# A rewrite of the staging of a dynamic convolution: halves of channels by blocks of 128, dynamic weights made by TensorE, no stacked copies, four chunks instead of three

## The diff under test

The halves of an image are now channels 0 to 127 and 128 to 255. The loads of image 0 come in pieces, with the constants on ScalarE's queue. The dynamic weights come from TensorE (`dynamic_weights`) and are evicted to the high part by ScalarE and to the low part by VectorE. The stacked copies and their DMAs are gone: `conv_second` makes the products with rows beyond a pair as 64x64 quarters, two chunks at a time. Chunks are 6 row pairs, and 8, 8, 4, 4 in the last image. GpSimd adds the output bias to X ahead of the units. ScalarE takes the statistics of five halves and part of image 0, and the orders of all lists differ. The diff is cut to its core; most of the removed lines are left out, since the listing above has them.

```diff
-CHUNKS = 3
+FCHUNKS = 3
+CHUNKS = 4
+PAIRS = CHUNKS // 2
+EVEN_CHUNKS = (6, 6, 6, 6)
+LAST_CHUNKS = (8, 8, 4, 4)
-SLOTS = 4
+TURNED = 3
+BEYOND = TURNED * K
+COMBOS = BEYOND + K
+PIECES = ((2, 2, 2), (2, 2, 1, 1))
+ACT_PIECES = (2, 1)
...
-        xd = x.rearrange("n (p t) f -> n p t f", t=HALVES)
+        xd = x.rearrange("n (t p) f -> n p t f", t=HALVES)
...
+        ON_ACT = {(1, 0), (2, 0), (2, 1), (3, 0), (3, 1)}
...
         @block.sync
-            def stack(n):
...
+            for t in range(HALVES):
+                for k in range(len(PIECES[t])):
+                    at = piece_cols(t, k)
+                    sp.dma_start(X[:, 0, t, at], xd[0, :, t, at]).then_inc(loaded0[t][k], 16)
+            for n in range(1, N):
+                for t in range(HALVES):
+                    sp.dma_start(X[:, n, t, :], xd[n, :, t, :]).then_inc(loaded[n][t], 16)
+                    if (n, t) == (1, 0):
+                        sp.dma_start(const[:, first[THIRD]:], consts[:, first[THIRD]:]).then_inc(third_in, 16)
...
         @block.gpsimd
+            def pre_add(n, pair, t):
+                pool.wait_ge(bias_known, 1)
+                pool.wait_ge(f_mm[n], FCHUNKS)
+                pool.wait_ge(maxima[n], MAXIMA[n])
+                r, k = chunk_rows(n, 2 * pair)
+                k += chunk_rows(n, 2 * pair + 1)[1]
+                at = X[:, n, t, PAR * SIDE * r:PAR * SIDE * (r + k)]
+                nc.gpsimd.tensor_scalar(at, at, out_bias[:, t:t + 1], None, ALU.add).then_inc(biased[n], 1)
...
+            weight_bounds()
+            row_weights()
+            tables()
+            f_low(0, 0, 1)
+            f_low(0, 1, 2)
+            for n in range(N):
+                if n > 0:
+                    f_low(n, 0, FCHUNKS)
+                for pair in range(PAIRS):
+                    pre_add_pair(n, pair)
...
         @block.scalar
+            def mean_and_square(src, cols, mean, square, scale_mean, scale_square):
+                nc.scalar.activation(unused[:, 0:cols], src, ACT.Identity, scale=scale_mean, accum_out=mean) \
+                    .then_inc(act_mean, 1)
+                means[0] += 1
+                act.wait_ge(act_mean, means[0])
+                about = shift[:, means[0] % N, 0:1]
+                nc.scalar.activation(about, mean, ACT.Identity, scale=-scale_square).then_inc(act_shift, 1)
+                act.wait_ge(act_shift, means[0])
+                return nc.scalar.activation(unused[:, 0:cols], src, ACT.Square, scale=scale_square, bias=about,
+                                            accum_out=square)
...
+            def half_stats(n, t):
+                if halves:
+                    m = halves[-1]
+                    act.wait_ge(act_stats[m], halves.count(m))
+                else:
+                    act.wait_ge(act_pieces, sum(ACT_PIECES))
+                halves.append(n)
                 act.wait_ge(loaded[n][t], 16)
...
+            def deviations(n):
+                act.wait_ge(means_mm[n], 1)
+                nc.scalar.activation(spread[:, n, :], stat(DEV_AT), ACT.Square).then_inc(spread_ready[n], 1)
+                nc.scalar.activation(negs[:, n, :], stat(NEG_AT), ACT.Identity).then_inc(neg_ready[n], 1)
+            def deviation_root(n):
+                act.wait_ge(pads_zero, 4)
+                act.wait_ge(squares_mm[n], 1)
+                nc.scalar.activation(std[:, n, :], stat(VAR_AT), ACT.Sqrt, scale=-1.0, bias=eps[:]) \
+                    .then_inc(std_ready[n], 1)
...
             def weights_high(n):
...
+                act.wait_ge(dyn_mm[n], 1)
+                nc.scalar.activation(dyn_hi[:, n].rearrange("p (b s) o -> p b (s o)", b=2),
+                                     ps[:, dyn_bank(n):dyn_bank(n) + 2, 0:DYN_COLS], ACT.Relu) \
+                    .then_inc(dyn_hi_ready[n], 1)
+            def y_out(n, pair):
+                act.wait_ge(conv_mm, PAIRS * n + pair + 1)
+                for c in (2 * pair, 2 * pair + 1):
+                    at, cols = chunk_cols(n, c)
+                    nc.scalar.activation(Y[:, n, at], ps[:, CONV_BANK + c % 2, 0:cols], ACT.Identity) \
+                        .then_inc(y_ready, 1)
+            piece_stats(0, 0)
+            piece_stats(0, 1)
+            piece_stats(1, 0)
+            deviations(0)
+            deviation_root(0)
             bias(0)
...
+            f_high(0, 0, 1)
+            f_full(0, 0, 1)
+            f_high(0, 1, 2)
             weights_high(0)
...
+            f_full(0, 1, 2)
+            f_high(0, 2, 3)
+            f_full(0, 2, 3)
+            half_stats(1, 0)
+            deviations(1)
+            deviation_root(1)
+            y_out(0, 0)
             bias(1)
...
             weights_high(1)
+            f_high(1, 0, FCHUNKS)
+            f_full(1, 0, FCHUNKS)
+            half_stats(2, 0)
             y_out(0, 1)
...
+            half_stats(2, 1)
+            deviations(2)
+            deviation_root(2)
             for n in range(1, N):
+                if n < LAST:
+                    bias(n + 1)
                 y_out(n, 0)
                 if n < LAST:
...
+                    weights_high(n + 1)
+                    if n + 2 < N:
+                        half_stats(n + 2, 0)
+                    f_high(n + 1, 0, FCHUNKS)
+                    f_full(n + 1, 0, FCHUNKS)
+                    if n + 2 < N:
+                        half_stats(n + 2, 1)
                 y_out(n, 1)
                 if n + 2 < N:
...
+                    deviations(n + 2)
+                    deviation_root(n + 2)
...
         @block.vector
+            def normalise(n):
+                dve.wait_ge(std_ready[n], 1)
+                root, part_a, part_b, scale = (norm[:, n, q, :] for q in range(4))
+                step(nc.vector.reciprocal(root, std[:, n, :]))
+                step(nc.vector.scalar_tensor_tensor(out=part_a, in0=stat(VAR_AT), scalar=EPS, in1=root,
+                                                    op0=ALU.subtract, op1=ALU.mult))
+                step(nc.vector.scalar_tensor_tensor(out=part_b, in0=part_a, scalar=0.5, in1=root,
+                                                    op0=ALU.mult, op1=ALU.mult))
+                step(nc.vector.scalar_tensor_tensor(out=scale, in0=part_b, scalar=1.5, in1=root,
+                                                    op0=ALU.add, op1=ALU.mult))
+                shape = [P, HALVES, CM]
+                dve.wait_ge(scaled_in, 1)
+                nc.vector.tensor_tensor(wcn_t[:, n], wct[:], scale.unsqueeze(2).to_broadcast(shape), ALU.mult) \
+                    .then_inc(wcn_ready[n], 1)
+            def centre(n):
+                dve.wait_ge(pads_zero, PADS)
+                dve.wait_ge(neg_ready[n], 1)
+                dve.wait_ge(maxima[n], MAXIMA[n])
+                shape = [P, HALVES, 4, MEAN + 1]
+                nc.vector.tensor_tensor(cent[:, n, :, :, 0:MEAN + 1],
+                                        feats[:, n, :, 0:MEAN + 1].unsqueeze(2).to_broadcast(shape),
+                                        negs[:, n, :].unsqueeze(2).unsqueeze(3).to_broadcast(shape), ALU.add) \
+                    .then_inc(cent_ready[n], 1)
...
+            def features(n):
+                dve.wait_ge(feats_mm[n], 1)
+                nc.vector.tensor_scalar(G[:, n, :], ps[:, SMALL_BANK, G_AT:G_AT + CM], 0.0, None, ALU.max) \
+                    .then_inc(G_ready[n], 1)
...
             def weights_low(n):
+                dve.wait_ge(dyn_hi_ready[n], 1)
+                lo, hi = (d[:, n].rearrange("p (b s) o -> p b (s o)", b=2) for d in (dyn_lo, dyn_hi))
+                nc.vector.scalar_tensor_tensor(out=lo, in0=ps[:, dyn_bank(n):dyn_bank(n) + 2, 0:DYN_COLS], scalar=0.0,
+                                               in1=hi, op0=ALU.max, op1=ALU.subtract).then_inc(dyn_lo_ready[n], 1)
...
             def unit(n, c, t):
...
+                dve.wait_ge(biased[n], HALVES * (c // 2) + t + 1)
+                dve.wait_ge(out_mm, made[n, c, t])
+                _, cols = chunk_cols(n, c)
+                rows = X[:, n, t, out_cols(n, c)].rearrange("p (r s w) -> p s r w", s=PAR, w=SIDE)
+                new = ps[:, bank:bank + PAR, 0:cols].rearrange("p s (r w) -> p s r w", w=SIDE)
+                nc.vector.tensor_tensor(rows, new, rows, ALU.add).then_inc(result, 1)
...
         @block.tensor
             def group_means(n):
...
+                pe.wait_ge(second_in, 16)
+                on_act = sum((n, t) in ON_ACT for t in range(HALVES))
+                if on_act:
+                    pe.wait_ge(act_stats[n], on_act)
+                if on_act < HALVES:
+                    pe.wait_ge(joined[n], HALVES - on_act)
+                if n == 1:
+                    pe.wait_ge(bias_known, 1)
+                elif n > 1:
+                    pe.wait_ge(G_ready[n - 1], 1)
+                for lanes in LANES:
+                    nc.tensor.matmul(stat(DEV_AT)[lanes], deviate[lanes, :], feats[lanes, n, :, MEAN],
+                                     start=True, stop=True)
```

(210 more changed lines are left out.)

764 lines of the change are left out of this document (293 added, 471 removed).

## The program it belongs to

```python
xn = _gn(x)                                            # x: 32 x 256 x 48 x 48
f   = relu(einsum('oc,nchw->nohw', Wc, xn) + bc)       # 256 -> 64 channels
gk1 = relu(mean(xn, axis=(2, 3)) @ Wc.T + bc)
g_kern = (gk1[:, :, None] * Wkk + bkk).reshape(N, 64, 3, 3)
xm  = xn.reshape(N, C, 3, 16, 3, 16).max(axis=(3, 5))  # 3x3 block maxima
sk  = relu(einsum('oc,nckl->nokl', Wc, xm) + bc)
dynW = relu(einsum('oj,ncjkl->nockl', Wck, stack([g_kern, sk], axis=2)) + bck)
y   = conv3x3(f, dynW) + b_ad                          # own 64x64x3x3 weights for each image
out = x + einsum('oc,nchw->nohw', Wf, y) + bf          # 64 -> 256 channels
```

## Where the time went without the edit

| | |
|---|---|
| time, median of 3 runs | 117.96 us (117.95 to 118.27) |
| profiled execution, slowest core | span 116.3 us |
| PE busy | 102.3 us (88%), 644 matmuls |
| DVE busy | 73.2 us (63%) |
| ACT busy | 54.7 us (47%) |
| POOL busy | 23.7 us (20%) |
| mean granted TensorE clock, cores 0 to 3 | 0.972, spans 106.6 to 108.7 us |
| mean granted TensorE clock, cores 4 to 7 | 0.833, spans 115.0 to 116.3 us |
| chain that ended last | PE 71%, DVE 11%, DMA 10% |

### One profiled run, no edit

The page is one execution under the profiler, slowest core; times in us unless marked ns, Lnnn a source line. Parts: engine busy times, 40 slices in busy tenths (PEclk is TensorE's granted clock), DMA queues, the critical chain, the costliest instruction groups (busy, mean ns, idle before and its releaser), DMA issues.

```text
span 116.3 us, 1738 instructions; the slowest of 8 cores (106.6 to 116.3 us)
## 1 busy us (share of the span) xinstructions
PE 102.3 (88%) x644; PEld 50.1 (43%) x644; DVE 73.2 (63%) x129; ACT 54.7 (47%) x96; POOL 23.7 (20%) x28
## 2 busy tenths in 40 slices
PE   0799169999998999999999999989999999979940
PEld 0445033455544764454535445426544444334410
DVE  0670878787959998989700969990042707396190
ACT  5005949979939669049999830110861010100100
POOL 8119900001000000000089140003874000000000
PEclk9999955898888888888888888888888888888885
DMA  5999999982398965406604460706137451619545
GB/s 120 178 279 299 348 352 330 336 311 69 102 187 190 285 247 125 114 0 271 269 7 119 119 271 0 276 3 267 27 92 234 155 228 49 271 64 395 217 188 218
DMA packets 6183, 22.12 MB, mean 190 GB/s; under 512 B 672, under 2 KB 928, under 8 KB 5280
## 3 DMA queue, kind: packets, MB, share of 16 engines
q1 hardware_dynamic: 6176, 22.02, 59.2%
HBM read 9.81 MB, written 9.44 MB: 166 GB/s over the span
## 4 chain that ended last, share of the span: by engine, by line
PE 71%; DVE 11%; DMA 10%; issue 2%; ACT 1%; SPq 1%; DVEq 1%
PE ps L876 18%; PE ps L916 16%; PE ps L888 13%; PE ps L839 13%; DMA X<-x 10%; DVE X L689 7%; PE ps L768 5%; PE ps L812 3%; DVE feats L620 1%; DVE strips L604 1%; PE ps L797 1%; PE ps L788 1%; PE ps L832 1%; ACT shares L441 1%; PE ps L799 1%
## 5 line engine op out<-in xcount | busy, mean ns | idle before, releaser
L689 DVE SCALAR_TENSOR_TENSOR X<-ps,out_bias,X 128x384 f32<-128x384 f32 x48 | 26.4, 609 | 23.7 <-PE ps L916 23.7
L916 PE MATMUL ps<-Y,const 64*128 64x384 f32 x96 | 23.3, 600 | 1.4 <-DVE X L689 1.4
L839 PE MATMUL ps<-X,wcn_t 128*64 128x384 f32 x96 | 21.4, 565 | 0.5 <-DVE X L689 0.5
L495 ACT ACTIVATE Y<-ps 128x384 f32<-128x384 f32 x12 | 5.9, 489 | 27.3 <-PE ps L888 27.2
L410 ACT ACTIVATE unused<-X 128x2304 bf16<-128x2304 f32 x6 | 12.7, 2114 | 7.9 <-DMA X<-x 7.9
L620 DVE TENSOR_REDUCE feats<-X 128x6 f32<-128x1536 f32 x8 | 13.8, 1737 | 0.0
L916 PEld LDWEIGHTS ps<-Y,const 64*128 64x128 f32 x96 | 9.3, 215 | 10.4 <-issue 10.4
L768 PE MATMUL ps<-f_hi 128*32 128x448 f16 x48 | 13.5, 441 | 0.0
L419 ACT ACTIVATE unused<-X,shift 128x2304 bf16<-128x2304 f32 x6 | 13.3, 2215 | 0.1
L839 PEld LDWEIGHTS ps<-X,wcn_t 128*64 128x64 f32 x96 | 8.9, 155 | 6.8 <-issue 4.9
L370 POOL TENSOR_TENSOR dyn_b<-const,pooled 128x768 f32<-128x768 f32 x2 | 3.0, 1490 | 42.8 <-DVE pooled L652 42.8
(11 more groups left out here) (91 smaller groups left out, 114.7 us busy)
## 6 DMA issues: line engine op xcount, KB each, us to landing
X<-x SPq DMA_DIRECT2D x7, 1152.0 KB, 13.7
out<-X SPq DMA_DIRECT2D x9, 768.0 KB, 3.9
out<-X SPq DMA_DIRECT2D x6, 384.0 KB, 3.0
X<-x SPq DMA_DIRECT2D x2, 576.0 KB, 10.7
even_stack<-f_hi SPq DMA_DIRECT2D x4, 169.0 KB, 2.7
odd_stack<-f_hi SPq DMA_DIRECT2D x4, 169.0 KB, 2.8
even_stack<-f_lo SPq DMA_DIRECT2D x4, 169.0 KB, 2.6
odd_stack<-f_lo SPq DMA_DIRECT2D x4, 169.0 KB, 2.8
```

The lines of the kernel that those rows point to most:

```text
L495: nc.scalar.activation(Y[:, n, CPIX * c:CPIX * (c + 1)], ps[:, conv_bank(n, c), 0:CPIX], ACT.Identity).then_inc(y_ready, 1)
L689: ins = nc.vector.scalar_tensor_tensor(out=rows, in0=ps[:, bank + q, 0:CPIX].rearrange("p (r w) -> p r w", w=SIDE), scalar=out_bias[:, t:t ...
L839: mm = nc.tensor.matmul(ps[CM * h:CM * (h + 1), F_BANK + c, 0:CPIX], wcn_t[:, n, t, :], rows_of(n, t, c)[:, h], start=(t == 0), stop=(t == ...
L916: nc.tensor.matmul(ps[:, bank + q, 0:CPIX], wft[lanes, t, :], Y[lanes, n, CPIX * c:CPIX * (c + 1)], start=True, stop=True).then_inc(out_mm, 1)
```

## Expected

TensorE was taken to bound the kernel before. Waits about 10 us longer, net of the 5.6 us credit, plus some 2 us fixed work gave 130 to 138 us, or near 123 at full clock; predicted 127, range 118.5 to 137.

## Timing with the edit

New time over old: 1.288, so slower.

The rewritten kernel takes 152.3 us (median of 4 runs, 151.61 to 152.65) against 117.95 us before. The ratio is 1.288, with a 95% interval from 1.282 to 1.294. The profiled execution of the rewritten kernel took 151.61 us and its slowest core has a span of 149.8 us.

The account below looks back on a forecast made before the run.

Parts of the forecast that it names:

- ScalarE takes the statistics behind the evictions of f: ScalarE's order: TensorE idles about 10 us before image 2's means, about 4 us for image 3, about 2 us for image 1.
- What idle time does to the clock: Cores 4 to 7, at 0.833: idle stretches may allow more clock; near 123 us at full clock, otherwise 130 to 138.
- The bias added by GpSimd "off the path": Output bias add on GpSimd: claimed to lie off the path, with no time put on it.
- A credit of 5.6 us for image 2's statistics in the kernel before: TensorE's wait for image 2's statistics chain, 51.09 to 56.68 us: a 5.6 us wait that goes away.
- The start gains about 2 us: Kernel start: about 2 us gained from a smaller last piece of image 0 and fewer warming products on the path.
- TensorE's work: Second products as quarters: up to 4 us less in four images; weight products and smaller chunks return about 1.5 us each image.

## Afterwards

### Why the direction was right and the size was not

The main cause: the rewrite makes TensorE wait for the other engines, and the clock falls to half behind most of the waits. TensorE was idle for 38.9 of 149.8 us, against 14.0 of 116.3 us before, and ran at 0.50 of full speed in four stretches. Its 860 products kept it busy for 110.9 us there, and for 90.0 us on a core that ran the same products at a mean clock of 0.990. Reordering ScalarE and VectorE and giving the bias back to VectorE, with every product and the whole order of TensorE left as they are, took the time from 152.3 to 125.85 us, 26.5 of the 34.3 us lost.

- **ScalarE takes the statistics behind the evictions of f: right.** I had forecast TensorE idle for about 10 us before image 2's means, about 4 us before image 3's and about 2 us before image 1's. They were 6.7 us, with another 2.6 us just ahead for the same evictions, then 3.9 us and 3.1 us. With the statistics of images 2 and 3 moved forward alone, the kernel took 140.6 us instead of 152.3. One such half moved back in the kernel before cost 5.9 us there (123.0 against 117.1).
- **What idle time does to the clock: the step that failed first.** I wrote that the idle stretches might let the slow cores have more clock, and priced the sum at the clock of before (130 to 138 us) or at full clock (123 us). Between the waits the slowest core did have 1.00 where it had 0.81 before. But behind the waits the granted clock fell from 1.00 to 0.50 and stayed there while TensorE worked, for 20 us after the first of them. My sum had no term for half the clock. With TensorE kept busy through the same waits by products of zeros, the mean clock of the profiled execution was 0.967 or more on every core, and the kernel took 142.9 us, 9.4 us less. That is what came back net of the waits that grew as TensorE reached them sooner.
- **The bias added by GpSimd "off the path": wrong, a term put at nothing.** No engine waited for GpSimd's additions, but they held VectorE up. Each addition of 128x1152 took 3.2 us, and a 128x128 multiplication of VectorE took 3.08 us beside them and 0.29 us without them. TensorE waited 3.8 us for its result before the small products that make the bias of image 3's f, and the clock fell there too. With the bias back on VectorE alone the kernel took 142.2 us, 10.1 us less. The Trainium skill, "SBUF — State Buffer", section "Who interferes with whom", states the rule: a VectorE instruction with two inputs in SBUF contends with a GpSimd instruction that reads SBUF; one with at most one input there does not, outside VectorE's two-port performance modes. The trace agrees: held up were only operations with both inputs in SBUF, while the addition of a PSUM tensor to X stayed at 0.76 us and the maxima at 2.5 us a half under the same GpSimd work.
- **A credit of 5.6 us for image 2's statistics in the kernel before: misread.** I took the time from 51.09 to 56.68 us of the chain as an idle TensorE. The chain goes through ScalarE and VectorE there, but TensorE was working on other products. This stretch of the kernel before shows 12.00 us of busy TensorE in 12.00 us (us, busy us and number of instructions of PE, PEld, DVE, ACT, POOL, then PEclk, DMA share, GB/s):

```profile
44.00:56.00 12.00, 12.00 (x85) 5.54 (x81) 11.08 (x18) 7.27 (x15) 0.00 (x0) 0.81 0.41 123
```

A chain tells which work ended last, and not that the other engines stood still. There was nothing for the change to give back, and without the credit my own sum at the clock of before starts at about 136 us instead of 130 us.
- **The start gains about 2 us: right.** The first product of the convolution came 0.2 to 3.3 us earlier, by core, 1.8 us in the mean. The first product of all waits longer, though: 7.3 us on the slowest core against 3.7 us before.
- **TensorE's work: about right.** The quarters overlap fully: twelve products of 64x288 on quarters take 0.37 us at a clock of 1.00, as long as three of 128x288 on the whole array. I expected the new weight products and the smaller chunks to cost 1.5 us an image and the quarters to save up to 1 us of it. Measured in the steady part, on a core near full clock, TensorE was busy for 19.4 us an image in the reordered rewrite and for 18.4 us in the kernel before, so 1.0 us more.

The effects do not add up. 9.4, 10.1 and 11.7 us came from one change at a time, and 18.5 us, not 21.8 us, from the last two together. The trace with both changes shows where a part went: the wait for the low part of image 1's weights grew from 0.7 us to 3.5 us.

The 8.75 us that are left between the reordered rewrite (125.85 us) and the kernel before (117.1 us beside it) are not added products. On the fastest core of each, at a clock of 0.990 and 0.980, TensorE was busy for 90.0 us and 89.9 us; that the two are equal is owed to fewer products of zeros at the start, about 10.0 us of them against 13.4 us. The 9.4 us between the spans of 116.0 and 106.6 us are idle time, 26.0 us against 16.7 us: 3.1 us more before the first products of the statistics, 6.7 us more from there to the end of image 2's projection, and none more in the rest. The slowest core of the reordered rewrite, at 123.6 us, has the half clock on top: TensorE was busy there for 99.8 us with the same products. Which waits of the first two images could still go was not tested.

### What to carry to other kernels

Before moving work to an engine with free time, list what stands in the in-order queues behind it: here ScalarE was busy for 35% of the span and VectorE for 47%, and both were late where it mattered. Price a wait of TensorE twice, once for itself and once for the clock behind it. And in a chain of waits, look at the busy time of the bounding engine in the same stretch before a piece of the chain is called idle.

### What the hardware showed that I had not expected

- On one core of the reordered rewrite the clock fell to 0.50 behind an idle time of 1.3 us and again behind two of 2.6 and 0.8 us. On another core, which ran the same program with the same idle times, it stayed at 1.00. Their spans were 123.6 and 116.0 us. So cores with the same work and the same waits can differ in time.
- After a fall the clock stayed at 0.50 through long stretches of work. In the rewritten kernel TensorE was busy for 7.6 of 9.0 us from 32.1 to 41.1 us and for 7.2 of 8.3 us from 41.1 to 49.4 us, and the clock came back at 52 us, in the projection that ran without a gap from 49.4 us. After a later fall it was busy for all of the 8.0 us from 74 to 82 us, and the clock was still at 0.50.
- The kernel before ran most of its time at a granted clock of 0.81 on cores 4 to 7, while the slowest core of the rewrite had 1.00 wherever it was not at 0.50. The slower kernel had the faster clock in its full stretches, and it didn't help.
- A VectorE operation on only 128x2 elements, of 0.16 us, took up to 2.97 us beside GpSimd's additions. Even the smallest step of a chain can be the one that is held up.
